# Layer 0's sums over a tile of edges as four products with 32 columns of weights each

## The chip, the core and the metric

The kernel runs on one core of a Trainium2 chip. The time is that of one execution on the device, in microseconds (us), and is given as the median of several runs. The core has five engines that run beside each other and wait for each other by semaphores: TensorE (PE: matmuls into PSUM; PEld is its loading of weights), VectorE (DVE), ScalarE (ACT), GpSimd (POOL) and SyncE (SP). DMAs are issued from the queues of SP, ACT and POOL.

## The reference

Two layers of a graph network over 6250 nodes and 200,000 edges, the edges sorted by destination. A node has 160 numbers: 64 scalars and 32 vectors of three. Layer 0, cut to what the change touches:

```
f_s, f_v = linear maps of the node's scalars and vectors
h = silu(edge_attr_8 @ fcW1 / sqrt(8));  w = h @ fcW2 / sqrt(64)     # per edge
xs, xv = f_s[src], f_v[src]                                          # gathered by edge
y0, y1 = edge_attr_4[:, :1], edge_attr_4[:, 1:4]
outA = wA * xs * y0                  # scalars times the first harmonic
outD = wD * <xv, y1> / sqrt(3)       # vectors times the other three
outB = wB * xs * y1                  # scalars times the other three
outC = wC * xv * y0                  # vectors times the first harmonic
agg  = segment_sum([outA, outD, outB, outC], dst)                    # sum over the edges of a node
x    = layernorm(x + cos(angle) * sc(x) + sin(angle) * maps(agg))
```

Of the weights, wA and wC go with y0 alone, wB and wD with y1 alone. Layer 1 gathers the new node rows by the same edges, multiplies them with the four harmonics without weights of the edges, sums, maps, applies a relu and normalises.

## The kernel before

**Tiles, chunks, windows.** 128 edges are a tile (P), 7 tiles a chunk (CH), and 224 chunks (NCH) cover all edges; the loops run over 56 steps (LOOPS) of 4 chunks (RING). As edges are sorted by destination, the edges of a chunk fall mostly into one window of 32 nodes (WIN). The sum over edges is a matmul whose contraction runs over the 128 edges of a tile: the weights are `spread`, 128 edges x 128 columns, which holds an edge's four harmonics in the columns of its destination node and zeros elsewhere; the moving operand holds the edges' rows. The result `window`, 128 rows (32 nodes x 4 harmonics) in one PSUM bank, is summed over the 7 tiles and then added to `slab`, a copy of 128 rows of the table of totals (`total0` or `total1`) in DRAM, row 4 x node + harmonic. A chunk that goes beyond a window gets further passes (a loop that is hardly ever entered; 225 passes for 224 chunks in each layer).

**Layer 0, chunk by chunk.**
- GpSimd gathers the seven tiles' source rows, one indirect DMA per tile (L590), into a ring of 4 chunks. Before it gathers into a slot it waits on `w_used` for all of the chunk that used the slot last (L579). Its code is written out, without a loop.
- ScalarE loads the radial features, and TensorE (`make_hidden`, L672) and ScalarE make `hidden`.
- TensorE (`make_weights`, L686) makes the edges' weights in `w_banks`: for each tile a product of 64 rows by 192 columns, the tiles alternating between rows 0 to 63 and rows 64 to 127.
- VectorE (`weigh`, L981 and L986) multiplies them with the gathered rows into `product`, 320 columns per edge: first 160 (D) with wA and wC, which belong to harmonic 0, then 160 (D to PROD) with wB and wD, which belong to harmonics 1 to 3.
- VectorE makes `spread` (`make_spread`): a comparison of destination and window node (L999, into `chosen`), then the product with the harmonics `edge_y` (L1003).
- TensorE sums the window (`sum_window`, L704): per tile one matmul, 128 columns of weights, 320 moving columns. Each f32 matmul is two pairs of weight load and product on the engine. Every row of `window` thus gets both halves of `product`, of which its harmonic needs one.
- VectorE adds it to `slab` (`add_window`): the first half times a mask that is 1 in rows of harmonic 0 (L1021), a drain, the second half times the opposite mask (L1024).
- SyncE loads the slab ahead of that (L636) once the store before is complete, and stores it after (L648).

**Order of the work.** It is written out by hand. TensorE's step for chunk c: `make_weights(c + 1)`, `make_hidden(c + 2)`, `sum_windows(c)`, and in one chunk of four the joining, transposing (L727, L740) or mapping (L746) of a finished tile of nodes. VectorE's: `weigh(c + 1)`, `spread` of c + 1, then `add_window(c)`, and in one chunk of four the splitting of radial features (L108 to L116). `window` is one buffer: TensorE waits for `window_added` before the next pass. SyncE in the first twelve steps of layer 0 also clears pieces of `total0` between load and store (L615), and in both layers loads totals of finished nodes (L608).

**Layer 1** shares `sum_over_edges`: its `sum_window` has 160 moving columns (the gathered rows themselves), its add is one plain tensor_tensor (L1018), and TensorE also fetches one tile in fourteen by matmul (L764) with a `match` made by VectorE (L1104).

Of the kernel before, what the change touches and what calls it, by code (L numbers as in the profile page):

```python
# [21 lines left out]
ALU = mybir.AluOpType  # L22
# [6 lines left out]
P = 128  # L29
NODES, EDGES = 6250, 200000  # L30
MUL0, MUL1 = 64, 32
D = MUL0 + 3 * MUL1
NY = 4
# [3 lines left out]
CH = 7  # L37
# [6 lines left out]
WIN = P // NY  # L44
# [42 lines left out]
PROD = 2 * D  # L87
# [37 lines left out]
def load_and_embed(nc, io, keep):  # L125


    with ExitStack() as ctx:
        def sb(name, shape, dt=F32):
            return ctx.enter_context(nc.sbuf_tensor(name, shape, dt))  # L130

        def sem(name):
# [7 lines left out]
        map0_scale = sb("map0_scale", [P, BLOCKS, 1])  # L140
# [43 lines left out]

        weights = (("fc1_rows", fc1_rows), ("fc1_masks", fc1_masks), ("fc2", keep["fc2"]),
                   ("window_nodes", keep["window_nodes"]), ("identity", keep["identity"]),
                   ("harmonic_mask", keep["harmonic_mask"]), ("map0", keep["map0"]), ("map0_scale", map0_scale))

        def front_bank(b):
            return banks[:, b % 2 * 3, :].rearrange("p (t a f) -> p t a f", t=2, a=2)  # L190
# [210 lines left out]
def sum_over_edges(nc, io, keep, layer, result=None):  # L401

    weighted = layer == 0
    table = keep["src_table"] if weighted else keep["x1_table"]
    total = keep["total0"] if weighted else keep["total1"]
    width = PROD if weighted else D
    with ExitStack() as ctx:  # L407
        def sb(name, shape, dt=F32):
            return ctx.enter_context(nc.sbuf_tensor(f"{name}{layer}", shape, dt))
# [8 lines left out]
        spread = sb("spread", [P, 2, CH, P])  # L418
        if weighted:
            late_chosen = sb("late_chosen", [P, CH, WIN])  # L420
        base = sb("base", [P, 1])
        slab = sb("slab", [P, D])
# [8 lines left out]
        window = psum("window", [P, 512])  # L431
# [36 lines left out]
        window_added = sem("window_added")  # L468
# [126 lines left out]
        @block.sync  # L595
        def _(sp):
            passes = sp.alloc_register(f"sp_passes{layer}")
            sp.reg_mov(passes, 0)
            if weighted:
                sp.wait_ge(keep["early_zeros"], 16 * EARLY)  # L600

            sp.dma_start(slab[:], total[0:P, :]).then_inc(slab_stored, 16)
            begun = node_counter(sp, "sp_begun")

            def load_node(tile):
                sp.sem_inc(totals_complete, 1)
                sp.wait_ge(transposed, tile + 1)
                sp.dma_start(sums[:], total[0:NT * P * NY, :].rearrange("(t p d) f -> t p (d f)", p=P, d=NY)[  # L608
                    bass.ds(tile, 1)].rearrange("t p f -> p (t f)")).then_inc(sums_in, 16)

            cleared = sp.alloc_register(f"sp_cleared{layer}")
            sp.reg_mov(cleared, 0)

            def clear(piece):
                sp.dma_start(total[bass.ds((piece + EARLY * BATCH) * PIECE, PIECE), :].rearrange(  # L615
                    "(p r) f -> p (r f)", p=P), keep["zeros"][:]).then_inc(late_zeros, 16)

            def next_piece():
                return sp.snap(cleared, min_val=0, max_val=LATE - 1)

            def add_windows(c, h, i, early=False):
                lo, hi = bounds(sp, c, addressed=True)
                ready = sp.value_load(keep["ready"][0:1, bass.ds(i, 1)]) if h == 0 else None
                if early:
                    with sp.If(hi >= EARLY_NODES - WIN):
                        with sp.If(sp.snap(cleared) < LATE):
                            with sp.Fori(next_piece(), LATE) as piece:
                                clear(piece)
                            sp.reg_mov(cleared, LATE)
                        sp.wait_ge(late_zeros, 16 * LATE)  # L630
                        sp.sem_inc(late_rows_seen, 1)
                with sp.Fori(lo, hi + 1, WIN) as base:
                    n = sp.snap(passes)
                    rows = total[bass.ds(base * NY, P), :]
                    sp.wait_ge(slab_stored, n * 16 + 16)
                    sp.dma_start(slab[:], rows).then_inc(slab_in, 16)  # L636
                    if h == 0:
                        tile = tile_of(sp, begun)
                        with sp.If(ready > tile + (base - lo) * NT):
                            load_node(tile)  # L640
                            sp.reg_add(begun, begun, 1)
                    if early:
                        with sp.If(sp.snap(cleared) < LATE):

                            clear(next_piece())
                            sp.reg_add(cleared, cleared, 1)
                    sp.wait_ge(window_added, sp.snap(passes) + 2)
                    sp.dma_start(rows, slab[:]).then_inc(slab_stored, 16)  # L648
                    sp.reg_add(passes, passes, 1)

            def loop_step(i, early=False):
                for h in range(RING):
                    add_windows(i * RING + h, h, i, early)

            if weighted:
                with sp.Fori(0, LATE_STEPS) as i:
                    loop_step(i, early=True)
                sp.wait_ge(late_zeros, 16 * LATE)
            with sp.Fori(LATE_STEPS if weighted else 0, LOOPS) as i:
                loop_step(i)  # L660
            n = sp.snap(passes)
            sp.wait_ge(slab_stored, n * 16 + 16)
            over_rest(sp, begun, load_node)
            sp.sem_inc(all_stored, 1)

        @block.tensor
        def _(pe):
# [28 lines left out]
            def sum_window(h, n, made, count):  # L696

                pe.wait_ge(window_added, n + 1)
                pe.wait_ge(made, count)
                rows = [(k, product[:, h % 2, k, :] if weighted else gathered[:, h, k, :]) for k in range(CH)]  # L700
                if not weighted and h % HALVES == 0:
                    rows[FETCHED_TILE:] = [(FETCHED_TILE, fetched_rows[:, h // HALVES, part, :]) for part in range(3)]
                for k, row in rows:
                    mm = pe.matmul(window[:, 0:width], spread[:, h % 2, k, :], row,  # L704
                                   start=(k == 0), stop=row is rows[-1][1])
                mm.then_inc(window_ready, 1)
                pe.reg_add(passes, passes, 1)

# [260 lines left out]
        def _(dve):  # L969
# [26 lines left out]
            def make_spread(c, h, first, place):  # L996

                dve.drain()
                nc.vector.scalar_tensor_tensor(  # L999
                    place, keep["dst"][:, bass.ds(c * CH, CH)].unsqueeze(2).broadcast_to([P, CH, WIN]), first,  # L1000
                    keep["window_nodes"][:].unsqueeze(1).broadcast_to([P, CH, WIN]), ALU.subtract, ALU.is_equal)
                dve.drain()
                return nc.vector.tensor_tensor(  # L1003
                    spread[:, h % 2, :, :].rearrange("p k (n d) -> p k n d", d=NY),
                    place.unsqueeze(3).broadcast_to([P, CH, WIN, NY]),
                    keep["y"][:, bass.ds(c * CH, CH), :].unsqueeze(2).broadcast_to([P, CH, WIN, NY]),
                    ALU.mult)

            def first_spread(c, h):
# [4 lines left out]
            def add_window(n):  # L1014
                dve.wait_ge(slab_in, n * 16 + 16)
                dve.wait_ge(window_ready, n + 1)
                if not weighted:
                    nc.vector.tensor_tensor(slab[:], window[:, 0:D], slab[:], ALU.add).then_inc(window_added, 1)  # L1018
                else:

                    nc.vector.scalar_tensor_tensor(slab[:], window[:, 0:D], keep["harmonic_mask"][:, 0:1],  # L1021
                                                   slab[:], ALU.mult, ALU.add)
                    dve.drain()
                    nc.vector.scalar_tensor_tensor(slab[:], window[:, D:PROD], keep["harmonic_mask"][:, 1:2],  # L1024
                                                   slab[:], ALU.mult, ALU.add).then_inc(window_added, 1)
                dve.reg_add(passes, passes, 1)

            def sum_windows(c, h):
# [13 lines left out]
            if not weighted:  # L1042
# [6 lines left out]
                for part in range(2):  # L1049
                    for g in range(NG):  # L1050
                        rows = slice(g * G, (g + 1) * G)
# [179 lines left out]
def build(nc, io, out):  # L1231
    with ExitStack() as ctx:
        def sb(name, shape, dt=F32):
            return ctx.enter_context(nc.sbuf_tensor(name, shape, dt))

        keep = {
            "all_rows": sb("rows", [P, NT + 1, D]),
            "row_sum": sb("row_sum", [P, NT + 1]),
            "row_square": sb("row_square", [P, NT + 1]),
            "attr": sb("node_attr", [P, NT]),  # L1240
            "twice_attr": sb("twice_attr", [P, NT]),
            "angle_consts": sb("angle_consts", [P, 4]),
            "src": sb("edge_src", [P, TILES + CH], I32),
            "dst": sb("edge_dst", [P, TILES]),
# [7 lines left out]
            "map1": sb("map1", [P, BLOCKS, OUTS[1]]),  # L1252
            "window_nodes": sb("window_nodes", [P, WIN]),
            "identity": sb("identity", [P, P]),
            "harmonic_mask": sb("harmonic_mask", [P, 2]),
            "zeros": sb("zeros", [P, PIECE // P * D]),
            "y_in": ctx.enter_context(nc.semaphore("y_in")),
            "early_zeros": ctx.enter_context(nc.semaphore("early_zeros")),
# [137 lines left out]
```

## Time and profile before

| what | value |
|---|---|
| time, median of 3 runs | 3937.33 us (3936.46 to 3941.08) |
| the profiled execution | 3943.14 us, of which its span is 3941.3 us |
| TensorE products busy | 3419.7 us, 87% of the span |
| TensorE weight loads busy | 2317.1 us, 59% |
| VectorE busy | 2629.9 us, 67% |
| GpSimd busy | 2881.0 us, 73% |
| ScalarE busy | 608.9 us, 15% |
| layer 0's gathers | 51.5 to 2027.4 us |
| layer 1's first gather | 2086.7 us |

Busy time is that of instructions as the profile records them; TensorE's products overlap, so its share is not that of an engine at its peak. A row of the timeline has start, duration, engine, line, operation, the tile written and those read, and how many instructions were merged (x14); in brackets stands how long the engine was idle before it and what ended that. "issue" stands for time in which an engine waited for nothing that the profile shows. An engine's idle time costs something only where it lies on the chain that ends last.

### The profile page before, as it was taken

How to read it: one execution, taken by the hardware profiler on the slowest of the kernel's cores; microseconds unless marked ns; L12 is line 12 of the kernel's file. 1: busy time of each engine (PE TensorE's matmuls, PEld its weight loads, DVE VectorE, ACT ScalarE, POOL GpSimd, SP SyncE). 2: the span in 40 equal slices, each digit the busy share in tenths (PEclk: the TensorE clock that was granted, in tenths of full speed). 3: DMA queues.
4: the chain of work that ended last, by engine and by line, in shares of the span. 5: the costliest groups of instructions: out<-in, count | busy, mean ns of one | idle time of the engine just before them, and what ended most of it. 6: DMA issues, size and time to landing. Idle time of an engine off the chain costs nothing. (4 is left out here: it accounts for less than half of the span.)

```text
span 3941.3 us, 75658 instructions
## 1 busy us (share of the span) xinstructions
PE 3419.7 (87%) x17658; PEld 2317.1 (59%) x17659; DVE 2629.9 (67%) x5036; ACT 608.9 (15%) x1826; POOL 2881.0 (73%) x3029
## 2 busy tenths in 40 slices
PE   4888788888888888888777999999999999999998
PEld 3555555555555555555554666666666666666665
DVE  4666666676676666666657776666666666666665
ACT  1121122121221221221123000000000000000000
POOL 4777777777777777777746777777777777777775
PEclk7889998998899898898887999999999999999998
DMA  9555555555555555554534333333333333333333
GB/s 287 165 168 167 164 134 137 135 140 132 135 137 135 136 136 133 134 135 131 133 89 110 102 97 93 97 94 97 97 94 98 94 97 97 93 97 97 93 96 86
DMA packets 437470, 482.31 MB, mean 122 GB/s; under 512 B 138352, under 2 KB 360624, under 8 KB 437168
## 3 DMA queue, kind: packets, MB, share of 16 engines
q0 software_dynamic: 145376, 249.86, 27.1%
q1 hardware_dynamic: 172640, 141.04, 11.8%
q10 hardware_dynamic: 119408, 90.96, 7.6%
q14 instruction: 37, 0.30, 0.0%
q8 instruction: 9, 0.15, 0.0%
HBM read 367.20 MB, written 114.37 MB: 122 GB/s over the span
## 5 line engine op out<-in xcount | busy, mean ns | idle before, releaser
L590 POOL DMA_INDIRECT gathered<-src_table,edge_src x1563 | 1488.3, 952 | 514.8 <-issue 465.0
L590 POOL DMA_INDIRECT gathered<-x_table,edge_src x1451 | 1385.7, 955 | 501.0 <-issue 441.7
L704 PE MATMUL window<-product,spread 128*128 128x320 f32 x3150 | 1053.2, 494 | 214.3 <-DVE slab L1024 206.4
L704 PEld LDWEIGHTS window<-product,spread 128*128 128x128 f32 x3150 | 678.6, 219 | 533.2 <-issue 349.1
L764 PE MATMUL fetch_bank_even<-row_parts,match 128*128 128x480 bf16 x2695 | 564.1, 366 | 0.4
L764 PE MATMUL fetch_bank_odd<-row_parts,match 128*128 128x480 bf16 x2695 | 563.7, 366 | 0.0
L704 PE MATMUL window<-gathered,spread 128*128 128x160 f32 x2924 | 450.8, 305 | 86.1 <-DMA gathered<-x_table,edge_src 47.8
L704 PEld LDWEIGHTS window<-gathered,spread 128*128 128x128 f32 x2924 | 417.9, 192 | 149.2 <-issue 121.7
L686 PE MATMUL w_banks<-fc,hidden 64*128 64x192 f32 x3136 | 393.5, 352 | 128.7 <-DVE spread L1003 115.4
L986 DVE TENSOR_TENSOR product<-w_banks,gathered 128x192 f32<-128x192 f32 x1568 | 486.6, 345 | 0.0
L981 DVE TENSOR_TENSOR product<-w_banks,gathered 128x256 f32<-128x256 f32 (+1 forms) x896 | 340.8, 380 | 210.6 <-DMA gathered<-src_table,edge_src 135.8
L686 PEld LDWEIGHTS w_banks<-fc,hidden 64*128 64x128 f32 x3136 | 290.2, 189 | 236.6 <-DVE spread L1003 159.8
L764 PEld LDWEIGHTS fetch_bank_even<-row_parts,match 128*128 128x128 bf16 x2695 | 263.5, 98 | 262.4 <-issue 2.2
L764 PEld LDWEIGHTS fetch_bank_odd<-row_parts,match 128*128 128x128 bf16 x2695 | 263.8, 98 | 261.8
L1104 DVE TENSOR_TENSOR match<-name_bank_even,node_ids 128x3200 bf16<-128x3200 f32 x111 | 380.1, 3424 | 25.3 <-issue 25.0
L1104 DVE TENSOR_TENSOR match<-name_bank_odd,node_ids 128x3200 bf16<-128x3200 f32 x110 | 376.7, 3424 | 27.3 <-issue 27.3
L1021 DVE SCALAR_TENSOR_TENSOR slab<-window,harmonic_mask,slab 128x160 f32<-128x160 f32 x225 | 86.3, 384 | 336.3 <-DMA slab<-total 318.2
L929 ACT ACTIVATE hidden<-hid_bank 128x512 f32<-128x512 f32 x224 | 132.8, 593 | 1141.0 <-DVE parts L116 618.8
L1018 DVE TENSOR_TENSOR slab<-window,slab 128x160 f32<-128x160 f32 x225 | 73.0, 324 | 345.1 <-PE window L704 334.6
L1003 DVE TENSOR_TENSOR spread<-chosen,edge_y 128x896 f32<-128x896 f32 x225 | 245.7, 1092 | 36.1 <-issue 35.8
L1003 DVE TENSOR_TENSOR spread<-w_banks,edge_y 128x896 f32<-128x896 f32 x224 | 244.6, 1092 | 36.0 <-issue 35.7
L802 ACT COPY turned<-turn_bank 128x512 f32<-128x512 f32 x98 | 57.3, 585 | 735.2 <-PE map_bank L740 735.2
(157 smaller groups left out, 2070.2 us busy)
## 6 DMA issues: line engine op xcount, KB each, us to landing
slab<-total SPq DMA_DIRECT2D x452, 80.0 KB, 1.9
total<-slab SPq DMA_DIRECT2D x450, 80.0 KB
sums<-total SPq DMA_DIRECT2D x98, 320.0 KB
radial<-radial_parts ACTq DMA_DIRECT2D x224, 128.0 KB
radial_parts<-parts ACTq DMA_DIRECT2D x165, 168.0 KB
gathered<-src_table,edge_src POOLq DMA_INDIRECT x1563
gathered<-x_table,edge_src POOLq DMA_INDIRECT x1451
total<-zeros ACTq DMA_DIRECT2D x55, 320.0 KB, 6.9
```

What stands on the lines that cost most here:

```text
L590: pool.indirect_dma_start(place, None, table, bass.IndirectOffsetOnAxis(keep["src"][0:rows, t:t + 1], axis=0),).then_inc(rows_in[h], 16)
L686: mm = pe.matmul(w_banks[:, b, j * WNUM:(j + 1) * WNUM], hidden[part, at:at + P], keep["fc2"][part, :], start=True, stop=True)
L704: mm = pe.matmul(window[:, 0:width], spread[:, h % 2, k, :], row, start=(k == 0), stop=row is rows[-1][1])
L764: mm = pe.matmul(fetch_banks[odd][:, 0:3 * D], match[:, half, b - PIECES[half], :], row_parts[:, b, :, :].rearrange("p a f -> p (a f)"), s ...
L802: nc.scalar.copy(turned[:, 0:512], turn_bank[:])
L929: nc.scalar.activation(hidden[:], hid_bank[:, 0:SPAN], ACT.Silu, scale=float(1 / np.sqrt(RAD))).then_inc(hid_active, 1)
L981: nc.vector.tensor_tensor(product[:, half, pair, :].rearrange("p t (a f) -> p t a f", a=2)[:, :, :, 0:MUL0], w[:, :, 0:2 * MUL0].rearrange ...
L986: last = nc.vector.tensor_tensor(product[:, half, k, :].rearrange("p (a f) -> p a f", a=2)[:, :, MUL0:D].rearrange("p a (c u) -> p a c u", ...
L1003: return nc.vector.tensor_tensor(spread[:, h % 2, :, :].rearrange("p k (n d) -> p k n d", d=NY), place.unsqueeze(3).broadcast_to([P, CH, W ...
L1018: nc.vector.tensor_tensor(slab[:], window[:, 0:D], slab[:], ALU.add).then_inc(window_added, 1)
L1021: nc.vector.scalar_tensor_tensor(slab[:], window[:, 0:D], keep["harmonic_mask"][:, 0:1], slab[:], ALU.mult, ALU.add)
L1104: nc.vector.tensor_tensor(match[:, half, 0:n, :], name_banks[odd][:, 0:P].unsqueeze(1).broadcast_to([P, n, P]), node_ids[:, first:first + ...
```

## The change

In layer 0 the one matmul per tile becomes four. Harmonic d has the 32 columns d x 32 to d x 32 + 31 of `spread` as weights, and writes the 32 rows of the same numbers in `window`, columns 0 to 159; for d = 0 the moving operand is the first half of `product`, for the others the second half. For this the order of columns in `spread` and of rows in `window` and `slab` goes from node x 4 + harmonic to harmonic x 32 + node, in both layers, and the slab's transfers get an address pattern with three levels on the side of DRAM, whose own order stays. In both layers the add is now the plain one; the masks and their load go.

```diff
-                   ("harmonic_mask", keep["harmonic_mask"]), ("map0", keep["map0"]), ("map0_scale", map0_scale))
+                   ("map0", keep["map0"]), ("map0_scale", map0_scale))
...
-                    rows = total[bass.ds(base * NY, P), :]
+                    rows = total[bass.ds(base * NY, P), :].rearrange("(n d) f -> d n f", d=NY)
...
-                    mm = pe.matmul(window[:, 0:width], spread[:, h % 2, k, :], row,
-                                   start=(k == 0), stop=row is rows[-1][1])
+                    if not weighted:
+                        mm = pe.matmul(window[:, 0:D], spread[:, h % 2, k, :], row,
+                                       start=(k == 0), stop=row is rows[-1][1])
+                        continue
+                    for d in range(NY):
+                        slots, half = slice(d * WIN, (d + 1) * WIN), slice(0, D) if d == 0 else slice(D, PROD)
+                        mm = pe.matmul(window[slots, 0:D], spread[:, h % 2, k, slots], row[:, half],
+                                       start=(k == 0), stop=(k == CH - 1))
...
-                    spread[:, h % 2, :, :].rearrange("p k (n d) -> p k n d", d=NY),
-                    place.unsqueeze(3).broadcast_to([P, CH, WIN, NY]),
-                    keep["y"][:, bass.ds(c * CH, CH), :].unsqueeze(2).broadcast_to([P, CH, WIN, NY]),
+                    spread[:, h % 2, :, :].rearrange("p k (d n) -> p k d n", d=NY),
+                    place.unsqueeze(2).broadcast_to([P, CH, NY, WIN]),
+                    keep["y"][:, bass.ds(c * CH, CH), :].unsqueeze(3).broadcast_to([P, CH, NY, WIN]),
...
-                if not weighted:
-                    nc.vector.tensor_tensor(slab[:], window[:, 0:D], slab[:], ALU.add).then_inc(window_added, 1)
-                else:
-                    nc.vector.scalar_tensor_tensor(slab[:], window[:, 0:D], keep["harmonic_mask"][:, 0:1],
-                                                   slab[:], ALU.mult, ALU.add)
-                    dve.drain()
-                    nc.vector.scalar_tensor_tensor(slab[:], window[:, D:PROD], keep["harmonic_mask"][:, 1:2],
-                                                   slab[:], ALU.mult, ALU.add).then_inc(window_added, 1)
+                nc.vector.tensor_tensor(slab[:], window[:, 0:D], slab[:], ALU.add).then_inc(window_added, 1)
```

## Rows read from the trace of the kernel before

**Rows 1.** The page's chain that ended last, shares by engine.

```profile
POOL 35%; issue 11%; DMA 0%; PE 0%; DVE 0%; SPq 0%; POOLq 0%; ACT 0%; DVEq 0%; ACTq 0%
```

**Rows 2.** Busy time by stretch: length, engines' busy us (instructions), granted clock, DMA share, GB/s.

```profile
core 0: us, PE busy (x) PEld busy (x) DVE busy (x) ACT busy (x) POOL busy (x), PEclk, DMA share, GB/s
51.50:2030.00 1978.50, 1606.57 (x7446) 1114.35 (x7447) 1301.61 (x3614) 396.80 (x1259) 1488.26 (x1563) 0.90 0.54 145
1100.00:1500.00 400.00, 334.30 (x1554) 231.44 (x1554) 272.56 (x758) 86.58 (x278) 303.21 (x318) 0.91 0.51 135
...
2400.00:2600.00 200.00, 191.21 (x1088) 124.14 (x1087) 138.20 (x134) 15.76 (x43) 151.56 (x160) 1.00 0.39 97
```

**Rows 3.** Waits of GpSimd, 100 to 2060 us: total us, times, longest.

```profile
POOL gathered L590 <- issue: 453.7, 1488, 0.5
POOL gathered L590 <- DVE spread L1003: 18.7, 24, 2.9
```

**Rows 4.** Waits, 200 to 600 us.

```profile
POOL gathered L590 <- DVE spread L1003: 14.6, 11, 2.9
```

**Rows 5.** Timeline of one chunk of layer 0, 1004 to 1011 us.

```profile
1004.69 1.56 PE L686 MATMUL w_banks<-fc,hidden 64*128 64x192 f32 x14
1004.80 0.38 DVE L1021 SCALAR_TENSOR_TENSOR slab<-window,harmonic_mask,slab 128x160 f32<-128x160 f32 x1 [1.94 <-PE window L704]
1005.26 0.38 DVE L1024 SCALAR_TENSOR_TENSOR slab<-window,harmonic_mask,slab 128x160 f32<-128x160 f32 x1
...
1006.19 0.39 PE L672 MATMUL hid_bank<-radial,fc 128*128 128x512 bf16 x1
1006.19 3.65 PEld L704 LDWEIGHTS window<-product,spread 128*128 128x128 f32 x14
...
1006.41 3.93 PE L704 MATMUL window<-product,spread 128*128 128x320 f32 x14
```

**Rows 6.** Timeline of TensorE, 1013 to 1026 us: a window after a wait, then node work.

```profile
1016.00 6.46 PE L704 MATMUL window<-product,spread 128*128 128x320 f32 x14 [3.35 <-DVE slab L1024]
1022.30 0.43 PE L727 MATMUL map_bank<-rows,identity 128*128 x2
...
1023.75 1.56 PE L686 MATMUL w_banks<-fc,hidden 64*128 64x192 f32 x14
```

**Rows 7.** Timeline of layer 1, 2500 to 2520 us: mapping a tile of nodes.

```profile
2510.36 1.52 PE L746 MATMUL map_bank<-map,turned 128*128 128x160 f32 x10
```

**Rows 8.** Single durations (ns, min/median/max), 1000 to 1100 us, of lines 704 and 686.

```profile
L704 PE MATMUL window<-product,spread x165: 432/433/897, 999.4 to 1096.5; 128*128 128x320 f32 x165
...
L686 PE MATMUL w_banks<-fc,hidden x168: 322/323/427, 1004.7 to 1099.4; 64*128 64x192 f32 x168
```

**Rows 9.** Groups of VectorE on the page: busy us, mean ns, idle before.

```profile
L1104 DVE TENSOR_TENSOR match<-name_bank_even,node_ids 128x3200 bf16<-128x3200 f32 x111 | 380.1, 3424 | 25.3 <-issue 25.0
L1018 DVE TENSOR_TENSOR slab<-window,slab 128x160 f32<-128x160 f32 x225 | 73.0, 324 | 345.1 <-PE window L704 334.6
L1003 DVE TENSOR_TENSOR spread<-chosen,edge_y 128x896 f32<-128x896 f32 x225 | 245.7, 1092 | 36.1 <-issue 35.8
```

**Rows 10.** Timeline of the slab's loop, 300 to 313 us.

```profile
302.28 0.33 SPq L648 DMA_DIRECT2D total<-slab  x1
...
309.60 0.36 SPq L636 DMA_DIRECT2D slab<-total  x1
...
311.62 0.38 DVE L1021 SCALAR_TENSOR_TENSOR slab<-window,harmonic_mask,slab 128x160 f32<-128x160 f32 x1 [3.66 <-DMA slab<-total]
...
312.49 0.35 SPq L648 DMA_DIRECT2D total<-slab  x1
```

**Rows 11.** Durations of DMA issues: the radial load (1000 to 1400 us), the slab load (200 to 600 us).

```profile
L919 ACTq DMA_DIRECT2D radial<-radial_parts x47: 519/538/1048, 1006.8 to 1398.6; - x47
...
L636 SPq DMA_DIRECT2D slab<-total x45: 332/357/362, 200.6 to 595.5; - x45
```

**Rows 12.** DMA queues on the page: an instruction queue's packets, MB, share.

```profile
q8 instruction: 9, 0.15, 0.0%
```

More of the change, by code:

```diff
@@ L405, in sum_over_edges @@
     total = keep["total0"] if weighted else keep["total1"]
-    width = PROD if weighted else D
     with ExitStack() as ctx:
@@ L1254, in build @@
             "identity": sb("identity", [P, P]),
-            "harmonic_mask": sb("harmonic_mask", [P, 2]),
             "zeros": sb("zeros", [P, PIECE // P * D]),
```

## The prediction

> **What bounds the kernel now.** I read the chain of waits first. Of its 46%, 35% are GpSimd's gathers and 11% is "issue", the pause ahead of each gather [rows 1]; TensorE and VectorE have under 1% there. The chain reaches back only through layer 1, so layer 0 needs views of its own. Busy time by stretch [rows 2]: GpSimd holds 1563 gathers in the 1978.5 us from 51.5 to 2030 us, 1.27 us each, and 318 in the 400 us from 1100 on, 1.258 us each; in layer 1 it is 160 in 200 us, 1.25 us each. Both layers have GpSimd's pace, and neither TensorE (0.84 busy at a granted clock of 0.91 in that stretch of layer 0) nor VectorE (0.68) sets it. A chunk has seven tiles, so GpSimd gives 7 x 1.25 = 8.75 us per chunk: that is the budget in which everything else must stay.
>
> GpSimd's own waits [rows 3] say how often that fails: 18.7 us over 24 waits for VectorE's `spread`, against 453.7 us of plain issue at 0.30 us each. In the stretch from 200 to 600 us alone it is 14.6 us over 11 waits [rows 4]; less the 0.30 us that each would have taken anyway, 14.6 - 3.3 = 11.3 us are truly lost, and 18.7 - 7.2 = 11.5 us in the whole layer. So all the time that a quicker TensorE or VectorE could give back in layer 0 is about 11 us, 0.3% of the kernel.
>
> **The change part by part.**
> *TensorE.* One chunk at the higher clock level, read from the timeline [rows 5]: `w_banks` starts at 1004.69, `hid_bank` at 1006.19, `window` at 1006.41 and lasts 3.93 us for its 14 instructions. I take 5.6 us for the three together. A node adds 1023.75 - 1022.30 = 1.45 us of joining and transposing [rows 6] and 1.5 us of mapping [rows 7]; 49 nodes over 224 chunks make 2.95 x 49 / 224 = 0.65 us. So TensorE needs 6.25 us of the 8.75 us, 2.5 us are free, and `window` may grow from 3.9 to 6.4 us before TensorE becomes the bound.
>
> Each tile's product (128 weight columns, 320 moving columns, two instructions) becomes four (32 weight columns, 160 moving columns), each again two instructions: 7 x 4 x 2 = 56 pairs of load and product per chunk where there were 14. One product lasts 433 ns at 320 columns and 323 ns at 192 [rows 8], so a column costs 110 / 128 = 0.86 ns, and 160 columns 0.14 us of streaming. No row shows strips of columns, so I bound `window` by neighbours. All 56 one after the other, at the pitch of 160-column products that share the array (ten in 1.52 us, 0.152 each [rows 7]): 8.5 us. At the pitch of `w_banks`, whose 64-row products alternate between halves of the array (1.50 / 14 = 0.107 us [rows 5]): 6.0 us. All four strips abreast: 56 x 0.152 / 4 = 2.1 us. I take two abreast, 56 x 0.152 / 2 = 4.3 us, for two reasons. `w_banks` runs at 0.107 us although 192 columns at 0.86 ns would be 0.165 us one by one, so two parts of the array do work at once, and its loads have 128 columns, which the 32-column ones don't. And the two instructions of one product go to the same strip, so if products start in order, the second must let the first stream out, and only it and the next strip's first can overlap. At 4.3 us TensorE needs 6.65 us of 8.75: hidden behind GpSimd, cost nothing. If that cover went, it would cost 0.4 us per chunk, 90 us. More 32-column loads cost nothing as long as they lie beside products.
>
> On that last point rows and the skill differ. Today 14 loads take 3.65 us beside 14 products of 3.93 us [rows 5], and all of them fill the same 128 rows. The Trainium skill, TensorE: Matmul & The Clock Gate, section Part 3: Packing small matmuls, says that a weight load overlaps running products only when its row group differs; the same page's Part 2 adds loads to a background buffer as an exception. By the first rule loads would stand between the products and the strips would be worth nothing (the first rival's result); by the rows they hide, and the sum stands.
>
> *VectorE.* The two masked adds take 1005.26 + 0.38 - 1004.80 = 0.84 us with the drain between them [rows 5]; the one plain add takes 0.324 us, as layer 1's does today [rows 9]. That is 0.52 us less, 225 times, 117 us of VectorE's time, all beside GpSimd's gathers except where GpSimd waits. The product that writes `spread` keeps 896 elements (1092 ns [rows 9]); its operands change which of them repeats innermost. `match` has the very pattern that it gets (one operand repeated in the middle, one innermost) and takes 3424 ns for 3200 elements [rows 9], 1.07 ns each, against 1.22 with all overhead for `spread`: no change, in both layers.
>
> *SyncE's slab transfers, both layers.* 128 rows of 640 bytes as before, but their DRAM side now jumps by four rows. The nearest three-level pattern is `radial`'s load, whose issue takes 0.538 us against 0.357 us of the slab load [rows 11]. Bounds: nothing, to 0.18 us per transfer. In layer 1 there is room: VectorE waits there for TensorE, not for the slab.
>
> *Where this meets the path.* In the stretch from 200 to 600 us the loop store, load, add decides: the store issued at 302.28 lets the next load go only at 309.60, it has landed at 311.62, and after two adds the next store goes at 312.49 [rows 10], 10.2 us for a chunk whose budget is 8.75. The 11.3 us lost there over about 45 chunks are 0.25 us each. The add gives 0.52 us back, two issues may take 0.36 us: net 0.16 us of 0.25 at the one end, more than all at the other. I take half of the 11.3 us, 5.5 us. What is late next is GpSimd itself. From 600 us on nothing is gained.
>
> Sum: the profiled execution took 3943.1 us (span 3941.3 and 1.8 around it); 3943.1 - 5.5 = 3937.6 us. The median of the runs shown is 5.8 us below that execution, so the forecast is 3932 us.
>
> **The rivals.**
> 1. The strips run one after another. `window` takes 8.5 us (7.7 us by streaming alone), TensorE 10.9 us per chunk (10.1 us), 2.1 us over budget, x 224 = +470 us (+300): 4410 us (4240). It decides as soon as `window` passes 6.4 us. For it: no row has strips of columns. Against it: the pitch of `w_banks`. 11%.
> 2. A floor per instruction keeps the pairs at the 0.107 us of `w_banks`. `window` takes 6.0 us, TensorE 8.35 us. On paper that fits; with the waits that `w_banks` and `window` have now for `spread` and the slab it would miss the budget in many chunks, 0 to 0.3 us on average, 0 to +65 us: 3970 us. 7%, of which 1% lies within no measurable change.
> 3. The loop of layer 0 no longer stays in the instruction memory. Its two copies of `window` per chunk grow from 28 to 112 instructions each. Today one instruction queue moved 9 packets in the whole run [rows 12], far fewer than the 56 laps of the loop, so loops are not fetched again. If the longer one were, with some five packets per lap and 2 us for each that isn't hidden (a slab's landing is 2 us [rows 10]), 2.5 us per chunk are added to 6.65: 0.4 us over, x 224 = +90 us, 4025 us. 4%. The Trainium skill, Runtime: NRT & Kernel Launch, section Instruction fetch mechanics, speaks for it: it says that an instruction memory is refilled in blocks and that a taken branch out of the window in hand stalls; it also gives TensorE's memory as larger than the others'.
> 4. TensorE's clock stays at its lower level because each product uses a quarter of the array. All of TensorE's work doubles: 2 x 6.65 = 13.3 us, +4.55 x 224 = +1020 us, 4950 us. Only short stretches are slow today (`window` at 6.46 us after a wait of 3.35 us [rows 6]), and `w_banks` with half the rows stays fast. 3%.
> 5. The relief is whole: the transfers cost nothing more, all 11.3 us and half a microsecond behind the last gather come back: 3926 us. For it: 0.52 us is twice the 0.25 us missing per chunk. Against it: `window` must not delay the add where the clock is low. 20%.
> 6. The scattered slab lands later and the early stretch gets longer, by 0.3 us x 45 = 14 us: 3950 us. 3%.
>
> **How the numbers follow.** The likeliest case, GpSimd's pace with part of the early waits gone, has 52%, 3932 us and its own range of 3927 to 3944 us. A measurement of this kernel tells 0.2%, 7.9 us, from no change. Faster by more: rival 5, 0.20. Within: 52% and 1% of rival 2, 0.53. Slower: rivals 1, 3, 4, 6 and the rest of 2, 0.11 + 0.04 + 0.03 + 0.03 + 0.06 = 0.27. The range from 3923 to 4000 us holds the likeliest case and rivals 2, 5 and 6, 82%; rivals 1, 3 and 4 are left out.
>
> **What would show it.** Right: `window`'s run at the higher clock between 3.5 and 5 us with starts of strips overlapping; GpSimd at 1.25 us per gather in 1100 to 1500 us; its waits for `spread` below 14.6 us in 200 to 600 us; one add of 0.32 us in layer 0; layer 1 as long as before. Wrong: `w_banks` or VectorE's `product` in layer 0 waiting regularly behind a `window` longer than 6.4 us, GpSimd waiting for `w_used` all through layer 0, a granted clock far from 0.90, instruction packets in every lap, or a slab landing far above 2 us.

## The result and the profile after

The changed kernel takes 4233.96 us (4229.52 to 4251.62) against 3938.18 us before, a ratio of 1.0757 (95% interval 1.0736 to 1.0778). The forecast was 3932 us with a range from 3923 to 4000 us: wrong by 302 us and in sign. The profiled execution was the longest of the four, 4251.6 us with a span of 4249.8 us, 308.5 us over that of before.

First, where the time went by layers. Two lines of the gathers' source line, with first and last start, from the kernel before and then from the changed one:

```profile
L590 POOL DMA_INDIRECT gathered<-src_table,edge_src x1563: 908/946/1168, 51.5 to 2026.5; - x196
L590 POOL DMA_INDIRECT gathered<-x_table,edge_src x1451: 903/946/1990, 2086.7 to 3915.7; - x182
```

```profile
L589 POOL DMA_INDIRECT gathered<-src_table,edge_src x1563: 906/946/1521, 51.4 to 2314.7; - x196
L589 POOL DMA_INDIRECT gathered<-x_table,edge_src x1451: 903/946/1989, 2395.7 to 4219.6; - x182
```

Layer 0's gathers take 2263.3 us where they took 1975.0 us: +288.3 us. Between the layers it is 81.0 for 60.2 us, +20.8 us; layer 1's gathers take 1823.9 for 1829.0 us, -5.1 us; the rest is 4.6 us at the end. Layer 1 runs with the new `spread` and the new slab transfers too and loses nothing.

Busy time by stretch of the changed kernel, with the columns of [rows 2]; one stretch of layer 0, one of layer 1:

```profile
1100.00:1500.00 400.00, 256.09 (x3056) 185.88 (x3048) 217.50 (x611) 74.55 (x237) 271.90 (x286) 0.79 0.45 120
...
2600.00:3000.00 400.00, 386.19 (x2193) 249.57 (x2192) 278.68 (x274) 33.24 (x91) 302.82 (x320) 1.00 0.38 97
```

In layer 0 every engine is less busy than before: TensorE 256 us for 334 us, VectorE 217.5 for 272.6 us, and GpSimd makes 286 gathers for 318. So no engine became the bound; something between them did. GpSimd's waits (100 to 2350 us) answer [rows 3]:

```profile
POOL gathered L589 <- issue: 423.9, 1385, 0.5
POOL gathered L589 <- DVE spread L1008: 342.9, 140, 9.9
```

140 waits for `spread` instead of 24; less 0.30 us each that is 301 us lost, against 11.5 us before. What `spread` in turn waits behind is seen in the waits from 1100 to 1500 us, first of the kernel before, then of the changed one:

```profile
DVE slab L1021 <- DMA slab<-total: 45.0, 27, 3.6
...
PE window L704 <- DVE slab L1024: 27.7, 19, 3.3
```

```profile
DVE slab L1022 <- DMA slab<-total: 142.8, 38, 8.2
...
PE window L709 <- DVE slab L1022: 99.5, 35, 7.4
```

VectorE stands at the add until the slab has landed, and TensorE behind VectorE, as there is one `window`. One chunk of the changed kernel in its timeline, the counterpart of [rows 5, 10]:

```profile
1202.92 0.64 SPq L647 DMA_DIRECT2D total<-slab  x1
...
1203.03 3.96 PE L709 MATMUL window<-product,spread 128*32 128x160 f32 x56 [4.45 <-DVE slab L1022]
...
1206.00 0.66 SPq L635 DMA_DIRECT2D slab<-total  x1
...
1210.55 0.94 POOL L589 DMA_INDIRECT gathered<-src_table,edge_src  x1 [3.49 <-DVE spread L1008]
...
1211.90 0.32 DVE L1022 TENSOR_TENSOR slab<-window,slab 128x160 f32<-128x160 f32 x1 [1.62 <-DMA slab<-total]
...
1212.25 0.62 SPq L647 DMA_DIRECT2D total<-slab  x1
...
1213.23 2.11 PE L709 MATMUL window<-product,spread 128*32 128x160 f32 x56
```

The loop goes from store to store in 1212.25 - 1202.92 = 9.33 us. Its parts: 3.08 us from the store's issue to the load's, 5.90 us from there until the slab has landed, one add of 0.32 us. `window` was done at 1206.99, five microseconds before the add. The strips themselves are better than I had forecast: 2.11 us at the higher clock level (a granted clock of 1.00 there) for what took 3.93 us, and 3.96 us after a wait, at the lower one (0.50).

A last pair of lines gives the clue to the DMAs, the page's line of packets before and after:

```profile
DMA packets 437470, 482.31 MB, mean 122 GB/s; under 512 B 138352, under 2 KB 360624, under 8 KB 437168
```

```profile
DMA packets 426531, 482.35 MB, mean 113 GB/s; under 512 B 127408, under 2 KB 349680, under 8 KB 426224
```

10,944 of the smallest packets are gone with nearly the same bytes moved. The loops make 900 slab transfers in both layers (225 loads and 225 stores in each), and 12 fewer for each make 10,800; the other 144 are gone in strips_plain_dma too, where the transfers are as before (138,208), so they belong to the masks' load. In the trace's packets, which it keeps by queue, start and size, sixteen packets of 4 bytes stand behind each slab transfer of the kernel before and four behind each of the changed one's loops. If each engine that takes part in a transfer closes it with one such packet, a slab transfer had sixteen engines and now has four.

### The profile page after: what moved, and what is told of

Same layout as the page of the kernel before. It is cut to its first block and busy times, and to the rows that moved or that the text cites. A ratio compares the mean times of both kernels' runs of the same rounds, so it can differ in the third digit from the quotient of the medians.

```text
span 4249.8 us, 94107 instructions
## 1 busy us (share of the span) xinstructions
PE 3221.0 (76%) x27108; PEld 2220.8 (52%) x27109; DVE 2530.8 (60%) x4811; ACT 614.2 (14%) x1826; POOL 2873.9 (68%) x3029
## 5 line engine op out<-in xcount | busy, mean ns | idle before, releaser
L709 PE MATMUL window<-product,spread 128*32 128x160 f32 x12600 | 733.2, 408 | 627.5 <-DVE slab L1022 617.8
L709 PEld LDWEIGHTS window<-product,spread 128*32 128x32 f32 x12600 | 531.7, 149 | 803.6 <-issue 681.0
L1022 DVE TENSOR_TENSOR slab<-window,slab 128x160 f32<-128x160 f32 x450 | 146.0, 324 | 1203.4 <-DMA slab<-total 944.9
L685 PE MATMUL w_banks<-fc,hidden 64*128 64x192 f32 x3136 | 438.3, 381 | 150.2 <-DVE spread L1008 104.5
L685 PEld LDWEIGHTS w_banks<-fc,hidden 64*128 64x128 f32 x3136 | 320.8, 209 | 269.1 <-DVE spread L1008 157.0
L1008 DVE TENSOR_TENSOR spread<-chosen,edge_y 128x896 f32<-128x896 f32 x225 | 245.7, 1092 | 36.1 <-issue 35.8
L1008 DVE TENSOR_TENSOR spread<-w_banks,edge_y 128x896 f32<-128x896 f32 x224 | 244.6, 1092 | 36.0 <-issue 35.7
L751 PE MATMUL map_bank<-map,turned 128*128 128x161 f32 (+1 forms) x980 | 161.5, 313 | 29.3 <-issue 26.8
L751 PEld LDWEIGHTS map_bank<-map,turned 128*128 128x128 f32 x980 | 144.1, 197 | 46.4 <-issue 43.6
```

What stands on the lines that cost most here:

```text
L685: mm = pe.matmul(w_banks[:, b, j * WNUM:(j + 1) * WNUM], hidden[part, at:at + P], keep["fc2"][part, :], start=True, stop=True)
L709: mm = pe.matmul(window[slots, 0:D], spread[:, h % 2, k, slots], row[:, half], start=(k == 0), stop=(k == CH - 1))
L751: mm = pe.matmul(results, turned[:, k * P:(k + 1) * P], node_map[:, k, :], start=(k == 0), stop=(k == BLOCKS - 1))
L1008: return nc.vector.tensor_tensor(spread[:, h % 2, :, :].rearrange("p k (d n) -> p k d n", d=NY), place.unsqueeze(2).broadcast_to([P, CH, N ...
```

## The experiments

Four theories stood at first. E: the address pattern's outermost level of four puts each slab transfer on 4 of the 16 DMA engines. S: the scattered rows are slow in themselves. I: the issue of a load is longer (0.65 for 0.34 us). P: TensorE's strips, with a granted clock of 0.79 for 0.91, are the cost.

**strips_plain_dma.** Strips kept, the slab's transfers back to DRAM's order.

```diff
-rows = total[bass.ds(base * NY, P), :].rearrange("(n d) f -> d n f", d=NY)
+rows = total[bass.ds(base * NY, P), :]
```

> The changed kernel with the strips and the single add as they are, but the slab's transfers back to 128 rows in DRAM's own order, two levels; totals land in other rows, so the rows' order is the part of the computation left out. Theories: E, the transfer's outermost level of four puts it on 4 of the 16 DMA engines; S, the scattered rows themselves are slow; I, the longer issue (0.65 us for 0.34 us); P, TensorE's strips (fifty-six pairs per chunk, granted clock 0.78 in layer 0) are the cost. E, S and I: 3925 to 3940 us, slab issue 0.34 us, GpSimd at 1.25 us per gather after 600 us. P: 4200 us or more, as before this edit.

3939.74 us against 3939.06 us, ratio 1.000 (0.9991 to 1.001). P falls: the same products, at a granted clock of 0.82 in 1100 to 1500 us, cost nothing. Between the layers it is 57.6 us again (2024.1 to 2081.7). GpSimd's waits (100 to 2060 us) are gone:

```profile
POOL gathered L589 <- issue: 463.6, 1520, 0.3
POOL gathered L589 <- DVE product L991: 1.2, 4, 0.3
POOL gathered L589 <- DVE spread L1008: 0.9, 3, 0.3
```

**masks_strided_dma.** The counterpart: the kernel before with this one line changed the other way.

> The kernel before with one matmul per tile and the two masked adds, and only the slab's transfers in the new three-level pattern; totals land in other rows. E, S and I: at least the 4234 us of the changed kernel, as the two adds make the same loop up to 0.52 us longer on 225 passes (+117 us): 4234 to 4350 us. P: 3938 us.

4324.57 us, ratio 1.0966 (1.0929 to 1.1003). The transfer alone makes the whole loss and more, within the 4234 to 4350 us expected: 90.6 us over the changed kernel, 0.40 us on each of 225 passes, most of the 0.52 us by which the single add is shorter.

**strips_outer32.** Three levels and jumps, but 32 outermost.

```diff
-rows = total[bass.ds(base * NY, P), :].rearrange("(n d) f -> d n f", d=NY)
+rows = total[bass.ds(base * NY, P), :].rearrange("(d n) f -> n d f", d=NY)
```

> The changed kernel with a slab pattern that has three levels and jumps through DRAM too, but with 32 as the outermost level and 4 within (partition n x 4 + d takes DRAM row d x 32 + n); totals land in other rows. E: 3925 to 3945 us and sixteen small packets per transfer again instead of four. S: about 4234 us. I: issue stays 0.65 us; two such issues per pass cost 0.6 us in the loop, x 225 = 135 us, about 4060 us.

3941.14 us, ratio 1.0008 (0.9998 to 1.0017). S falls. I falls too, since the issue stays long, as the durations of 1100 to 1500 us show (ns, min/median/max):

```profile
L635 SPq DMA_DIRECT2D slab<-total x46: 551/588/602, 1105.3 to 1496.5; - x46
L647 SPq DMA_DIRECT2D total<-slab x45: 592/607/632, 1108.1 to 1494.0; - x45
```

Its packets under 512 B are 138,209, as with the plain transfers (138,208). E stands.

**strips_outer8.** The same with 8 outermost.

```diff
-rows = total[bass.ds(base * NY, P), :].rearrange("(n d) f -> d n f", d=NY)
+rows = total[bass.ds(base * NY, P), :].rearrange("(d n) f -> n d f", d=16)
```

> The changed kernel with a slab pattern whose outermost level is 8 with 16 rows within; totals land in other rows. If the outermost level gives the number of engines: 8 small packets per transfer, about 7200 fewer packets under 512 B than with sixteen engines, and a time between 3940 us (16 or more) and 4234 us (4): 3945 to 4080 us. If four is special in another way: 3940 us.

4029.49 us, ratio 1.0236 (1.0215 to 1.0256), between four and sixteen as E has it. The page's line:

```profile
DMA packets 430132, 482.36 MB, mean 120 GB/s; under 512 B 131009, under 2 KB 353281, under 8 KB 429825
```

131,009 small packets are 7200 fewer than in strips_outer32: 8 fewer on each of the 900 transfers.

**strips_four_dmas.** An attempt at a cure: one DMA per harmonic, 32 rows outermost in each.

```diff
-sp.dma_start(slab[:], rows).then_inc(slab_in, 16)
+for d in range(NY):
+    sp.dma_start(slab[d * WIN:(d + 1) * WIN, :], rows[d]).then_inc(slab_in, 16)
...
-sp.dma_start(rows, slab[:]).then_inc(slab_stored, 16)
+for d in range(NY):
+    sp.dma_start(rows[d], slab[d * WIN:(d + 1) * WIN, :]).then_inc(slab_stored, 16)
```

> The changed kernel, computing the reference, with each slab transfer as four DMAs of 32 rows (one harmonic each, two levels, outermost 32). E: all engines take part again, against four issues of 0.33 us one after the other, 1.0 us more per transfer, 2 us per pass in a loop that has about 1 us of room: 3930 to 4050 us, below the changed kernel's 4234 us. S: 4234 us or more. I: issue is 1.3 us per transfer instead of 0.65 us, 1.3 us more per pass, x 225 = +290 us: about 4500 us.

4305.31 us, ratio 1.0913 (1.0881 to 1.0945): slower than the change, outside what E gave (3930 to 4050 us) and outside I's 4500 us; S's 4234 us or more would hold it, but S fell with strips_outer32. Its timeline:

```profile
1110.87 0.32 DVE L1025 TENSOR_TENSOR slab<-window,slab 128x160 f32<-128x160 f32 x1 [3.11 <-DMA slab<-total]
1111.22 1.75 SPq L650 DMA_DIRECT2D total<-slab  x4
...
1117.88 1.93 SPq L637 DMA_DIRECT2D slab<-total  x4
...
1124.22 0.32 DVE L1025 TENSOR_TENSOR slab<-window,slab 128x160 f32<-128x160 f32 x1 [7.75 <-DMA slab<-total]
```

Issues take 1.75 and 1.93 us where 0.62 and 0.66 us stood, but from the last store's issue to the first load's pass another 4.9 us, and from the last load's issue to the add 4.4 us. That four small transfers land no sooner than one on four engines was not foreseen. Each does lie on sixteen engines: queue 1 of SyncE moves 215,792 packets for 172,496 with plain transfers, 48 more for each of 902 transfers.

E leaves a question: layer 1 has the same transfers and loses nothing. What else is on those engines in layer 0? `radial`'s load, 128 KB per chunk, is written as "k (b e) -> b k e" with b = 2, an outermost level of two. By the small packets' count it would lie on two engines, 64 rows of 1 KB on each.

**strips_radial_split.** The changed kernel with that load as two DMAs of 64 rows.

```diff
-pe.wait_ge(radial_in[h % 2], lap(i, h, 2) * 16)
+pe.wait_ge(radial_in[h % 2], lap(i, h, 2) * 32)
...
-act.dma_start(radial[:, h % 2, :],
-              rows[:, 0:2 * SPAN].rearrange("k (b e) -> b k e", b=2)).then_inc(radial_in[h % 2], 16)
+for b in range(2):
+    act.dma_start(radial[b * K_HALF:(b + 1) * K_HALF, h % 2, :],
+                  rows[:, b * SPAN:(b + 1) * SPAN]).then_inc(radial_in[h % 2], 16)
```

> The changed kernel, computing the reference, with the load of the radial features (128 KB per chunk, outermost level of two before) as two DMAs of 64 rows each. That few engines carry a slab transfer is taken as shown; open is why that costs so much more in layer 0 than in layer 1, which has the same transfers. Theory C, collision: a pattern with an outermost level of two lies on two engines, and slab rows on the same engines queue behind its 64 rows of 1 KB; without it the loop fits again: 3940 to 4060 us. Theory Q, queueing behind everything (gathers, splits, zeros) on four engines: 4200 to 4240 us as before this edit.

3930.94 us, ratio 0.9985 (0.9975 to 0.9994): the whole loss is gone, with the slab's transfers still on four engines. ScalarE's queue shows that the load did move, in the changed kernel and here:

```profile
q10 hardware_dynamic: 119408, 90.96, 6.9%
```

```profile
q10 hardware_dynamic: 126128, 90.98, 7.7%
```

6720 more packets over 224 loads are 30 each: from 2 to 2 x 16. And the slab is in time (waits, 1100 to 1500 us):

```profile
DVE slab L1023 <- DMA slab<-total: 0.2, 1, 0.2
```

C, the collision, stands against Q; only its range, 3940 to 4060 us, was missed by 9 us on the good side. No record names an engine, but the packets' times show the two that are shared. Counted are the transfers of layer 0 beside which SyncE's queue moved nothing else. In the changed kernel the four closing packets of a slab store that runs beside rows of the radial load (122 stores) come 2.58, 2.68, 5.71 and 5.86 us after its issue (medians); those of the 76 other stores from 2.49 to 2.67 us. For loads it is 3.08, 3.29, 4.70 and 4.82 us (99 loads) against 2.79 to 3.02 us (36). So two of the slab's four engines are held up by the radial load and the other two are not. With that load split, all four come from 2.53 to 2.68 us behind a store beside it (27 stores).

The next table has the time from a transfer's issue to the end of its last row, in us: medians, in brackets the number of transfers, for layer 0 from 1100 to 1500 us and for layer 1, which has no radial load, from 2600 to 3600 us.

| | load alone | load beside radial rows | store alone | store beside radial rows |
|---|---|---|---|---|
| before, layer 0 | 1.68 (17) | 4.03 (30) | 1.40 (33) | 3.32 (14) |
| changed, layer 0 | 3.07 (16) | 4.66 (25) | 2.76 (19) | 5.88 (21) |
| strips_radial_split, layer 0 | 3.70 (26) | 3.47 (20) | 2.41 (43) | 2.64 (2) |
| before, layer 1 | 1.63 (122) | | 1.44 (122) | |
| changed, layer 1 | 3.14 (123) | | 2.47 (122) | |

So four engines by themselves cost about 2.5 us per pass (layer 1), for which the loop has room; the collision comes on top, and then it has none. A long transfer also meets radial rows more easily, but with the load split those that meet them are no longer than the others. The four DMAs of strips_four_dmas collide too: from 1100 to 1500 us the last row of a load ends 1.01 us after the last issue is done where it runs alone, and 3.91 us where it runs beside radial rows (19 loads each).

The Trainium skill, DMA: Bandwidth & Descriptors, section Why a DMA increments its semaphore by 16 and not by 1, says that a copy takes the largest number of engines, up to 16, that divides the outermost level of both sides, and that copies from SyncE's and ScalarE's queues take the lowest-numbered ones. The packets agree with the first at 2, 4, 8 and 16; which numbers the engines have no run here shows, but two sets that start at the same engine would share just the two that are seen late. The rule was there to be read, and the forecast did not use it.

**masks_radial_split.** The same split in the kernel before.

> The kernel before with the same split of the radial load alone. C: the slab's transfers lose a collision on two of their sixteen engines too, and the 11 us of early waits shrink: 3928 to 3936 us. Q: 3939 us.

3937.67 us, ratio 1.0004 (0.9994 to 1.0014): C's 3928 to 3936 us is missed and Q's 3939 us is nearer, although the waits that C spoke of went: GpSimd waited for `spread` once, 0.3 us, from 100 to 2060 us. Between the two profiled executions the gathers took 7.8 of the 11.5 us back (1496.1 us busy, mean 957 ns; it was 1488.3 us, 952 ns). The 3.7 us that are left don't show in the medians; the profile of before is of an execution 5.8 us above the median of its three. The page's group here:

```profile
L590 POOL DMA_INDIRECT gathered<-src_table,edge_src x1563 | 1496.1, 957 | 502.3 <-issue 475.4 <-POOLq L128 26.4 <-DVE product L987 0.3
```

**strips_in_turn.** Plain transfers, and the order of products turned to seven tiles of a strip, then the next strip.

```diff
-for k, row in rows:
+for d, (k, row) in ((d, kr) for d in range(NY if weighted else 1) for kr in rows):
...
-        continue
-    for d in range(NY):
+    else:
```

> Strips with the plain slab transfers (time 3940 us; totals land in other rows), and the order of the products turned: seven tiles of strip 0, then seven of strip 1, and so on, so that neighbours share a strip. Theory A, strips work abreast only when neighbours in the order differ in strip: window goes from 2.1 us to 7.7 to 8.5 us at the higher clock level, TensorE to 10.1 to 10.9 us per chunk, 4240 to 4410 us, the first rival of the prediction at its price. Theory O, TensorE takes products of other strips ahead of their order: 2.1 us and 3940 us.

4020.88 us, ratio 1.0214 (1.0194 to 1.0234), under A's 4240 us and over O's 3940 us. `window` takes 6.25 us, between A's 7.7 us and O's 2.1 us:

```profile
1204.04 5.93 PEld L708 LDWEIGHTS window<-product,spread 128*32 128x32 f32 x56 [0.23 <-issue]
1204.04 6.25 PE L708 MATMUL window<-product,spread 128*32 128x160 f32 x56 [0.25 <-issue]
```

```profile
1100.00:1500.00 400.00, 378.42 (x3328) 310.29 (x3357) 239.14 (x673) 81.84 (x264) 295.20 (x311) 1.00 0.49 131
```

So strips do lose most of their overlap when neighbours share one, and 6.25 us is where TensorE starts to bound, at 378 of 400 us busy: the prediction's limit of 6.4 us was nearly right, and the kernel 2% slower just below it. Not all of that is shown to be TensorE's: VectorE also waits 63.6 us of these 400 for the slab, against 8.0 us in strips_plain_dma. The granted clock is 1.00 here with the same quarter-array products that stood at 0.79 in the changed kernel, so strips alone don't bring the low clock; and the waits for the slab aren't needed for it, as it is 0.82 in strips_plain_dma without them.

**Is the 0.15% a gain, and whose?** Three runs on one chip. The first, strips_radial_split_again, repeats strips_radial_split:

> The changed kernel with the radial load as two DMAs once more, against the kernel before in more rounds. If its 0.15% lead is real: 3930 to 3934 us, ratio 0.998 to 0.999. If it was chance: 3938 us.

3929.67 us against 3936.34 us, ratio 0.9985 (0.9976 to 0.9994), the same lead again. Strips with the radial load split is the fastest kernel of the study. The second is masks_strided_radial_split:

> The kernel before (one matmul per tile, masked adds) with the three-level slab transfer and the split radial load; totals land in other rows. Theory L, the lead comes from the loop in which nothing waits any more, strips and the single add included: 3937 us or more, as two adds make the loop 0.52 us longer. Theory G, the lead comes from the gathers themselves, whose mean fell from 952 and 955 ns to 950 ns with slab transfers on four engines: 3931 us.

3936.2 us, ratio 1.0005 (0.9996 to 1.0014): a little under L's bound of 3937 us, and not G's 3931 us. The third is strips_plain_radial_split:

> Strips, plain slab transfers on all engines, split radial load; totals land in other rows. L: 3931 us or less, with no waits of GpSimd for spread. G: 3938 to 3940 us, with the gathers' mean at 955 to 957 ns.

3939.02 us, ratio 1.0009 (1.0 to 1.0018): as G has it, not L. So neither theory holds for both: the lead needs the strips and the four-engine transfers together. What differs in the profiles is the gathers' own duration in layer 0, in the order strips_radial_split_again, masks_strided_radial_split, strips_plain_radial_split:

```profile
L589 POOL DMA_INDIRECT gathered<-src_table,edge_src x1563 | 1486.7, 951 | 504.5 <-issue 474.0 <-POOLq L128 28.7 <-DVE spread L1009 1.2
```

```profile
L590 POOL DMA_INDIRECT gathered<-src_table,edge_src x1563 | 1496.6, 958 | 502.4 <-issue 471.4 <-POOLq L128 26.1 <-DVE product L987 3.7
```

```profile
L589 POOL DMA_INDIRECT gathered<-src_table,edge_src x1563 | 1494.8, 956 | 503.7 <-issue 475.7 <-POOLq L128 27.7 <-DVE product L992 0.3
```

951, 958 and 956 ns: with 1563 gathers in a row that is up to 11 us. Each is from one execution, and that of the 958 ns took 3942.85 us, 6.65 us above its kernel's median, so 958 ns is likely too high for it. Why they differ stays open.

## Why the prediction was wrong, point by point

- *The bound.* Right: GpSimd's pace of 1.25 us per gather is the floor, and all that TensorE and VectorE saved in strips_plain_dma (68 us and 26 us of the 400 from 1100 us on) bought nothing.
- *TensorE.* Hidden, as forecast, but the term was 4.3 us and measured 2.11 us. I let the two instructions of one product follow each other in their strip, so that only two strips overlap. Four overlap: in the run at 1213.23 us the products start 7, 7, 6 and 116 ns apart, over and over, so four come per 0.136 us, which is about the time that 160 columns stream. On the weight loads the prediction rightly followed its rows: the 56 loads take 1.79 us beside the products' 2.11 us, all on the same 128 rows. That is not as the Trainium skill, TensorE: Matmul & The Clock Gate, section Part 3: Packing small matmuls, has it, by which a load overlaps running products only when its row group differs.
- *VectorE.* Right: one add of 0.324 us, `spread` at 1092 ns.
- *SyncE's slab transfers.* This is the step that failed. "128 rows of 640 bytes as before" looked at what is moved, and the bounds, nothing to 0.18 us per transfer, at how long the issue takes. Both missed what the new outermost level of four does to the landing: by the closing packets 32 rows on each of four engines instead of 8 on each of sixteen, and two of the four are the radial load's. Where 0 to 0.36 us per pass stood, layer 1 shows 2.5 us, and layer 0 from 1100 to 1500 us 3.0 us (means of load and store, 3.25 + 2.08 us before and 4.26 + 4.05 us after). The prediction's own sign, a slab landing far above 2 us, is there: 5.90 us in the chunk shown. Even the issue of a load was outside the bounds (0.65 for 0.34 us), though strips_outer32 shows that this costs nothing measurable. The row I took as nearest, `radial`'s load, was the other half of the collision, and I read only its issue from it.
- *Where this meets the path.* The loop of store, load and add was found, but placed in 200 to 600 us alone. VectorE already waited 45.0 us for the slab from 1100 to 1500 us in the kernel before, so the loop ran close to the budget of 8.75 us all through layer 0. At about 400 / 41 = 9.76 us per pass it is 1.0 us over, x 225 = 227 us by that stretch alone; the early stretch, with 38 passes in 400 us, has more. The forecast took the 7.3 us of [rows 10] from a store's issue to the next load's as given. They had the same collision in them, on two of sixteen engines: fourteen of that store's closing packets come by 304.22 us, its last 16 rows only from 307.37 us on, after the radial load's last row at 307.12 us.
- *The 11 us to be won.* This fell as well. masks_radial_split and strips_plain_dma took the waits away and the median stayed; in their profiles the gathers are 5 and 4 ns longer each. A wait that goes is no gain until the floor under it is known to that precision.
- *The rivals.* Rival 6 had the mechanism, a slab that lands later, at 14 us and 3%: its price took 0.3 us per pass and only 45 passes. Rival 1's 4240 us is near the measured time by chance; its `window` of 7.7 us was not there. Rival 2's pitch of 0.107 us per pair was not there: four pairs take 0.136 us. Rival 3 did not happen: one instruction queue moved 14 packets instead of 9 in the whole run, not five per lap. Rival 4's low clock appeared in part (0.79 for 0.91), but strips_plain_dma at 0.82 loses no time by it. Rival 5's 3926 us is near the 3930 us of the split radial load, by another way.

## What to carry to other kernels

When a transfer's address pattern changes, look at its outermost level on both sides before its bytes: in these runs a level of 8, 4 or 2 left it 8, 4 or 2 engines, and the profile page's count of small packets shows it at once. A transfer inside a loop (store, load, add) must be priced from issue to landing beside its neighbours, and the loop's room read over the whole layer, not only where it already overflows. Two transfers with short outermost levels can meet on the same engines, as the slab's and the radial load's did; curing either one was enough here.

## What the runs showed of the hardware

- Four strips of 32 columns, each with f32 products of its own, work four abreast: 2.11 us for 56 products, against 3.93 us for 14 of full width and twice the columns. In strip order it is 6.25 us, less than the 56 x 0.136 = 7.6 us of one after another: at each change of strip some products start 6 or 30 ns after the one before instead of 136 ns, so TensorE starts some of the next strip early.
- A transfer of 80 KB whose outermost level is four takes about twice as long to its last row as one of sixteen engines even with nothing in its way (layer 1: a load 3.14 for 1.63 us, a store 2.47 for 1.44 us), and where rows of another transfer stand on two of the four, those two finish 1.4 us (loads) to 3.1 us (stores) after the others.
- Four DMAs of 20 KB in a row, each on sixteen engines, were hardly quicker or slower from the first issue to the last row than one of 80 KB on four: 2.93 for 3.14 us (load) and 2.75 for 2.47 us (store) in layer 1.
- Gathers of one and the same kind average 950 to 958 ns in layer 0 from one profile to another, which is worth 0.3% where they are the floor.
